# Graph attention and routed feed-forward on one core: node scores computed as rows, half of the normalised rows written by ScalarE, and the last routing batch shared by VectorE and GpSimd

## What was changed

Start. The score matmuls of a block now hold the two columns of the attention vector and move 512 columns of the transposed input, so that two rows of scores come out; ScalarE copies them from PSUM, and TensorE transposes them back, 128 nodes at a time. Thirteen tiles (4 before) are transposed on TensorE, the other twelve (21 before) are loaded transposed. VectorE normalises the even tiles, ScalarE the odd ones from a shift that VectorE computes; each block's store also waits for ScalarE. Three weight loads and the sums of `w_self` come later.

Last routing batch. Of its six chunks of three pairs GpSimd makes two and VectorE four. The ring of one-hot buffers has 18 places (6 before) in a region of its own. The last four steps of the gates and the ten of the expert table are put between VectorE's one-hots; the expert totals have a signal of their own, behind that of the ranks. TensorE's filler matmuls in this stage are fewer.

```diff
 X_LOADS = ((0, 1), (1, 2), (3, 4), (7, 6), (13, 6), (19, 6))
-BY_PE = 4
-XT_LOADS = ((BY_PE, 9), (13, 12))
+BY_PE = 13
+XT_LOADS = ((BY_PE, TILES - BY_PE),)
...
-ROUTE_RING = 2
+ROUTE_RING = 6
+BY_POOL = 2
+POOL_CONSTS = 13
+TABLE_STEPS = 10
...
+TOTALS_AT = 64
...
-        hot_row, o = carve(xg_words, 0, [ROUTE_RING * CHUNK, 2 * P], fp16)
-        assert o <= RING * TR
...
+        hot_row, o = carve(late, o, [ROUTE_RING * CHUNK, 2 * P], fp16)
+        hot_cell, o = carve(late, o, [ROUTE_RING * CHUNK, HALF_CELLS], fp16)
...
-            x_first_load(1)
-            x_first_load(2)
+            for n in range(1, 5):
+                x_first_load(n)
             xT_first_load(0)
-            x_first_load(3)
-            x_first_load(4)
-            xT_first_load(1)
             x_first_load(5)
...
             for n, (a, m) in enumerate(BLOCKS):
                 sp.wait_ge(z_ready, 2 * (n + 1))
+                sp.wait_ge(hn_by_act, min(2 * (n + 1), TILES // 2))
                 sp.dma_start(ztab[a:a + m, :].rearrange("(t p) c -> p t c", p=P), rows[:, a // P:(a + m) // P, :])\
                     .then_inc(z_stored, 16)
...
+            pool.wait_ge(for_pool, 2)
+            last_b = len(ROUTES) - 1
+            for i in range(CHUNKS_OF[last_b] - BY_POOL, CHUNKS_OF[last_b]):
+                pool.wait_ge(token_psum, chunk_no(last_b, i) - ROUTE_RING + 1)
+                for pair_at, j, at in chunk(last_b, i):
+                    nc.gpsimd.tensor_scalar(hot_row[:, at, :], iota_h, row_of[:, pair_at:pair_at + 1], None, ALU.is_equal)
+                    last = nc.gpsimd.tensor_scalar(hot_cell[:, at, :], iota_h[:, 0:HALF_CELLS], cell_f[:, pair_at:pair_at + 1],
+                                                   token_id[:, j:j + 1], ALU.is_equal, ALU.mult)
+                last.then_inc(pool_consts, 1)
...
+            def s_rows_copy(n):
+                a, m = BLOCKS[n]
+                act.wait_ge(s_rows_psum, n + 1)
+                if n >= 2:
+                    act.wait_ge(s1_psum, n - 1)
+                nc.scalar.activation(s_rows[0:2, n % 2, 0:m], ps[5 + n % 2][0:2, 0:m], ACT.Copy).then_inc(s_rows_ready, 1)
+
+            def hn_other(t):
+                act.wait_ge(shift_ready, t // 2 + 1)
+                nc.scalar.activation(rows[:, t, 0:C], x_all[:, t, :], ACT.Identity, bias=shift[:, t:t + 1],
+                                     scale=rstd[:, t:t + 1]).then_inc(hn_by_act, 1)
...
-            for t in range(0, TILES, 2):
-                if t < BY_PE:
-                    raw_T_copy(t)
-                    raw_T_copy(t + 1)
-                root(t, min(t + 2, TILES))
+            for t in range(0, TILES + 3, 2):
+                if t < TILES:
+                    root(t, min(t + 2, TILES))
+                for i in (t, t + 1):
+                    if i < BY_PE:
+                        raw_T_copy(i)
+                if t >= 4 and t % 4 == 2 and (t - 6) // 4 < len(BLOCKS):
+                    s_rows_copy((t - 6) // 4)
+                if 2 <= t < TILES + 1:
+                    hn_other(t - 1)
+            for n in range((TILES + 2 - 6) // 4 + 1, len(BLOCKS)):
+                s_rows_copy(n)
...
-                transposed(ps[t], x_all[:, t, :]).then_inc(raw_T_psum, 1)
-
-            def s_of(t):
-                n = t * P // G
-                if t < BY_PE:
-                    pe.wait_ge(raw_T_ready, t + 1)
-                else:
-                    pe.wait_ge(xT_first[columns_in[t]], 16)
-                if t * P % G == 0 and n >= 2:
+                if t >= 4:
+                    pe.wait_ge(raw_T_ready, t - 3)
+                transposed(ps[t % 4], x_all[:, t, :]).then_inc(raw_T_psum, 1)
+
+            def s_rows_of(n):
+                a, m = BLOCKS[n]
+                for t in range(a // P, (a + m) // P):
+                    if t < BY_PE:
+                        pe.wait_ge(raw_T_ready, t + 1)
+                    else:
+                        pe.wait_ge(xT_first[columns_in[t]], 16)
+                if n >= 2:
+                    pe.wait_ge(s_rows_ready, n - 1)
+                for c in range(KC):
+                    last = mm(ps[5 + n % 2][0:2, 0:m], att_v[:, c, :], xT[:, c, a:a + m], start=(c == 0), stop=(c == KC - 1))
+                last.then_inc(s_rows_psum, 1)
+
+            def s_back(n):
+                a, m = BLOCKS[n]
+                pe.wait_ge(s_rows_ready, n + 1)
+                if n >= 2:
                     pe.wait_ge(z_ready, 2 * (n - 1))
-                at = 2 * (t - n * KG)
-                for c in range(KC):
-                    last = mm(ps[5 + n % 2][:, at:at + 2], xT[:, c, t * P:(t + 1) * P], att_v[:, c, :],
-                              start=(c == 0), stop=(c == KC - 1))
-                if t % KG == KG - 1 or t == TILES - 1:
-                    last.then_inc(s1_psum, 1)
+                for i in range(m // P):
+                    last = tr(ps[4 + 3 * (n % 2)][:, 2 * i:2 * i + 2], s_rows[0:2, n % 2, i * P:(i + 1) * P], ident[0:2, 0:2])
+                last.then_inc(s1_psum, 1)
...
+            done = 0
             for t in range(1, BY_PE):
                 raw_T(t)
-            pe.wait_ge(centred, 1)
-            for t in range(TILES):
-                s_of(t)
+                if t == KG:
+                    pe.wait_ge(centred, 1)
+                if t % KG == 0:
+                    s_rows_of(done)
+                    if done:
+                        s_back(done - 1)
+                    done += 1
+            for n in range(done, len(BLOCKS)):
+                s_rows_of(n)
+                s_back(n - 1)
+            s_back(len(BLOCKS) - 1)
...
             def route_rest(first):
                 for b in range(first, len(ROUTES)):
                     rank_of(b)
-                    stay_busy(20)
-                    for i in range(CHUNKS_OF[b]):
+                    stay_busy(8)
+                    own = CHUNKS_OF[b] - (BY_POOL if b == len(ROUTES) - 1 else 0)
+                    for i in range(own - 1):
                         tokens_of(b, i)
                         stay_busy(3)
-                stay_busy(10)
+                        if i and own + i - 1 < CHUNKS_OF[b] - 0:
+                            tokens_of(b, own + i - 1)
+                            stay_busy(3)
+                    tokens_of(b, own - 1)
+                    stay_busy(3)
+                stay_busy(3)
                 slots_of()
                 stay_busy(30)
...
                 if b == len(ROUTES) - 1:
-                    totals = ps[5][:, RANK_AT + RB * E:RANK_AT + (RB + 1) * E]
+                    last.then_inc(rank_psum, 1)
+                    totals = ps[2][:, TOTALS_AT:TOTALS_AT + E]
                     mm(totals, ones[:, 0:P], seen, start=True, stop=False)
                     last = mm(totals, ones[:, 0:P], prefix[:, :, n - 1], start=False, stop=True)
                 last.then_inc(rank_psum, 1)
 
             def tokens_of(b, i):
-                pe.wait_ge(onehot_ready, chunk_no(b, i) + 1)
+                by_pool = i - (CHUNKS_OF[b] - BY_POOL) if b == len(ROUTES) - 1 else -1
+                if by_pool >= 0:
+                    pe.wait_ge(pool_consts, POOL_CONSTS + by_pool + 1)
+                else:
+                    pe.wait_ge(onehot_ready, chunk_no(b, i) + 1)
                 for q, j, at in chunk(b, i):
                     last = mm(ps[1][0:HALF_CELLS, 0:2 * P], hot_cell[:, at, :], hot_row[:, at, :], start=(b == 0 and q == 0),
-                              stop=(b == len(ROUTES) - 1 and q == 2 * (ROUTES[b][1] - ROUTES[b][0]) - 1))
+                              stop=(b == len(ROUTES) - 1 and q == (CHUNKS_OF[b] - BY_POOL) * CHUNK - 1))
                 last.then_inc(token_psum, 1)
...
-            def link(ins):
-
+            def linked(ins):
                 count[0] += 1
                 ins.then_inc(chain, 1)
+
+            def settled():
                 dve.wait_ge(chain, count[0])
+
+            def link(ins):
+
+                linked(ins)
+                settled()
...
+            def shift_of(u):
+                t = 2 * u + 1
+                dve.wait_ge(rstd_ready, u + 1)
+                v.scalar_tensor_tensor(shift[:, t:t + 1], mv2a[:, t, 0:1], -1.0, rstd[:, t:t + 1], ALU.mult, ALU.mult)\
+                    .then_inc(shift_ready, 1)
...
                 for t in mine:
                     if t:
                         norm(t)
+                    if t == 2:
+                        att_centred()
                 if u:
                     inv_std(u - 1)
                 for t in mine:
                     mean_var(t)
-                if u == 1:
-                    att_centred()
+                if u and 2 * u - 1 < TILES:
+                    shift_of(u - 1)
                 if u == 2:
                     dve.wait_ge(ones_set, 1)
                 if u:
-                    for t in range(2 * u - 2, min(2 * u, TILES)):
-                        hn_of(t)
-                if u >= 4 and u % 2 == 0:
-                    s_scaled(u // 2 - 2)
```

(163 more changed lines are left out.)

## The program it belongs to

```python
def layernorm(x): return (x - mean(x)) / sqrt(var(x) + 1e-5)

def gnn(h, w, src, dst, W_self, W_func, W_att):      # 3125 nodes x 256, 53125 edges sorted by dst
    z = h @ W_func.T
    e = leaky_relu(concat([z[src], z[dst], w]) @ W_att.T)    # slope 0.01
    alpha = segment_softmax(e, dst)
    h_new = h @ W_self.T + segment_sum(alpha * z[src], dst)
    return h + relu(where(degree > 0, h_new, h))

def ffn(x, router_w, w1, w2, w3):                    # 8 experts of 682, top 2
    gates = normalised_top2(softmax(x @ router_w.T))
    return sum_e gates[e] * (silu(x @ w1[e].T) * (x @ w3[e].T)) @ w2[e].T

x = x + gnn(layernorm(x), ...)
x = x + ffn(layernorm(x), ...)
```

## The kernel as it stood

| what | value |
|---|---|
| time before, median of 3 runs | 1023.49 us (1023.33 to 1026.15) |
| profiled execution, its own time | 1021.92 us |
| its span in the profile | 1020.1 us |
| TensorE busy | 841.9 us (83%) |
| VectorE busy | 629.8 us (62%) |
| ScalarE busy | 444.9 us (44%) |
| GpSimd busy | 588.8 us (58%) |
| gathers of `ztab` (L853, GpSimd), 416 | 398.7 us busy, mean 958 ns, idle before them 159.4 us, of which 122.8 us "issue" |
| last store of `ztab` in the chain | 32.00 to 36.13 us, then the first gather |
| TensorE busy in 10 to 32 us, granted clock | 21.78 of 22.00 us, 1.00 |
| VectorE busy in 10 to 32 us | 18.77 us |
| VectorE busy in 607 to 627 us | 18.07 of 20.00 us |
| totals matmuls (L1334, L1335) in the chain | 0.32 and 0.44 us, from 612.65 us |
| TensorE busy in 700 to 1020 us, granted clock | 307.88 of 320.00 us, 0.99 |

### One profiled run, no edit

The page is one execution under the profiler, slowest core; times in us unless marked ns, Lnnn a source line. Parts: engine busy times, 40 slices in busy tenths (PEclk is TensorE's granted clock), DMA queues, the critical chain, the costliest instruction groups (busy, mean ns, idle before and its releaser), DMA issues.

```text
span 1020.1 us, 19279 instructions
## 1 busy us (share of the span) xinstructions
PE 841.9 (83%) x4478; PEld 700.7 (69%) x4479; DVE 629.8 (62%) x2247; ACT 444.9 (44%) x1020; POOL 588.8 (58%) x554
## 2 busy tenths in 40 slices
PE   7865969856766776677568968999999999999995
PEld 7512545545654665566456856899999999999994
DVE  7535565546656677766577869646566565656553
ACT  2123333554565446545644852343434343343331
POOL 1477777777777777777777002635365453645332
PEclk9877989987888789788878999999999999999998
DMA  9886766565554455555554235444343522222221
GB/s 310 272 283 197 219 177 199 139 205 147 148 143 133 137 149 143 133 149 137 142 147 131 62 111 165 122 101 83 85 96 66 128 39 42 42 38 41 37 42 21
DMA packets 81701, 131.61 MB, mean 129 GB/s; under 512 B 21404, under 2 KB 56737, under 8 KB 81137
## 3 DMA queue, kind: packets, MB, share of 16 engines
q0 software_dynamic: 30720, 69.90, 29.0%
q1 hardware_dynamic: 43705, 54.35, 17.1%
q10 hardware_dynamic: 7200, 6.56, 1.9%
HBM read 112.89 MB, written 17.86 MB: 128 GB/s over the span
## 4 chain that ended last, share of the span: by engine, by line
PE 64%; DVE 13%; DMA 7%; issue 6%; POOL 5%; DVEq 2%; ACT 1%; POOLq 0%; ACTq 0%; SPq 0%
PE bank L1480 20%; PE bank L1417 15%; PE bank L1526 8%; DMA early<-ztab,early 6%; POOL early L853 5%; PE bank L1378 4%; PE bank L1514 3%; PE bank L1533 3%; PE bank L1206 2%; PE bank L1286 2%; DVE acc L1990 2%; PE bank L1289 2%; PE bank L1252 1%; DVE early L1933 1%; PE bank L1186 1%
## 5 line engine op out<-in xcount | busy, mean ns | idle before, releaser
L853 POOL DMA_INDIRECT early<-ztab,early x416 | 398.7, 958 | 159.4 <-issue 122.8
L1480 PE MATMUL bank<-split_w,operands 128*128 x1344 | 246.6, 326 | 1.6 <-DVE operands L2132 1.3
L1417 PE MATMUL bank<-early,W 128*128 128x258 f32 x832 | 234.3, 434 | 4.1 <-DVE W L1967 3.6
L1480 PEld LDWEIGHTS bank<-split_w,operands 128*128 128x128 f32 x1344 | 210.0, 189 | 5.6 <-issue 3.5
L1417 PEld LDWEIGHTS bank<-early,W 128*128 128x128 f32 x832 | 172.5, 217 | 52.4 <-issue 21.8
L919 POOL DMA_INDIRECT xg<-ttab,slot_rows x56 | 58.4, 1043 | 220.5 <-DVE late L2173 149.3
L1081 ACT ACTIVATE W<-early 128x128 f32<-128x128 f32 x208 | 91.0, 484 | 124.7 <-PE bank L1417 115.7
L1378 PE MATMUL bank<-ident,early 128*16 128x128 f32 x104 | 24.2, 380 | 125.0 <-DVE early L1950 125.0
L912 POOL DMA_INDIRECT out_rows<-late,slot_rows x56 | 90.4, 1615 | 38.4 <-issue 14.7
L1378 PEld LDWEIGHTS bank<-ident,early 128*16 128x16 f32 x104 | 10.4, 120 | 136.7 <-DVE early L1950 133.4
L1161 ACT ACTIVATE late<-bank 128x384 f32<-128x384 f32 x56 | 27.4, 489 | 172.2 <-PE bank L1480 166.4
(11 more groups left out here) (253 smaller groups left out, 1386.0 us busy)
## 6 DMA issues: line engine op xcount, KB each, us to landing
W<-in_wt SPq DMA_DIRECT2D x26, 512.0 KB, 5.8
W<-in_experts SPq DMA_DIRECT2D x40, 266.5 KB, 2.8
early<-ztab,early POOLq DMA_INDIRECT x416, 2.8
W<-in_experts SPq DMA_DIRECT2D x3, 2132.0 KB, 9.0
early<-in_x SPq DMA_DIRECT2D x26, 128.0 KB, 2.2
early<-ztab SPq DMA_DIRECT2D x25, 128.0 KB, 2.7
early<-in_xt SPq DMA_DIRECT2D x25, 128.0 KB, 3.4
out_rows<-early ACTq DMA_DIRECT2D x25, 128.0 KB, 2.0
```

Source lines behind the costliest of these rows:

```text
L853: nc.gpsimd.indirect_dma_start(out=zg[:, k * KG + c, :], out_offset=None, in_=ztab, in_offset=bass.IndirectOffsetOnAxis(ap=src_here[:, k / ...
L1417: last = mm(ps[2 + k // 2 % 2][:, 0:ZR], prob_hot[:, k % 3, c * P:(c + 1) * P], zg[:, k * KG + c, :], start=(k % 2 == 0 and c == 0), stop= ...
L1480: last = mm(bank[:, 0:n], x[:, (k % 2 * KC + c) * P:(k % 2 * KC + c + 1) * P], split_w[:, bass.ds(at + (part + w + c * H), n)], start=(i = ...
```

## A guess before measuring

It took TensorE to bound the start and VectorE the last routing batch, with GpSimd's gathers pacing the stream and TensorE the experts: 1023.5 - 2.1 (start) - 3.2 (routing) = 1018.2 us, range 1013.5 to 1022.5.

## Timing with the edit

Change in run time: +0.51%.

| kernel | median us | lowest to highest | runs |
|---|---|---|---|
| before | 1023.41 | 1021.5 to 1026.15 | 6 |
| changed | 1029.2 | 1026.31 to 1029.43 | 6 |

The ratio is 1.0051, with a 95% interval of 1.0039 to 1.0064: slower by half a per cent. The profiled execution of the changed kernel took 1026.31 us (span 1024.5 us) and was the fastest of its six, so its trace shows 4.4 us of the 5.8 us.

The account below looks back on a forecast made before the run.

Parts of the forecast that it names:

- GpSimd's one-hots: Last routing batch: GpSimd makes its twelve one-hots within VectorE's 7 us, the condition for the 3.2 us gain.
- the routing term: Last routing batch: fewer VectorE pairs and totals matmuls off the path save about 3.2 us.
- The way to the other side: GpSimd's one-hots over 1 us each, TensorE waits 3.5 us longer, start gains nothing: about 1027 us; slower had 0.07.
- VectorE's saving: Last routing batch: six pairs less on VectorE at 0.41 us each save 2.5 us.
- The rest of the routing term: Last routing batch: totals matmuls off the path save 0.8 us; moved gates steps cost 0.5 us, hidden latencies return as much.
- TensorE's end: Start: TensorE's transposes and score passes end near 29.4 us instead of 31.7 us, a gain of about 2.3 us.
- the carry-through: Start to gather stream: an earlier first gather carries through almost whole to the time, 2.1 us.
- A pass of 512 columns: Start, TensorE's row scores: 0.45 to 0.55 us a pass, 25 passes, 11 to 14 us.
- 18 further transposes: Start, TensorE: nine more tiles to transpose, 18 x 0.27 = 4.9 us.

## Afterwards

### Why the prediction was wrong

It forecast 1018.2 us and a gain; the kernel took 1029.2 us (1.0051, interval 1.0039 to 1.0064) and lost.

**Main cause: GpSimd's one-hots, the step on which the routing term stood.** The prediction took off 3.2 us for the last routing batch "if GpSimd makes its twelve one-hots within VectorE's 7 us". They took 10.7 us. TensorE could only then add the last chunks, the expert stage started late, and VectorE idled 6.9 us. From the last logits to the first gather of tokens the changed kernel took 23.6 us, and without GpSimd's share 19.4 us. With the routing change alone the kernel took 1029.11 us (ratio 1.0045, interval 1.0032 to 1.0058), with the start change alone 1023.16 us (0.9987), and with all of the change but GpSimd's share set to none 1023.79 us (0.9996, 0.9983 to 1.0008). The way to the other side that the prediction named, over 1 us for each of GpSimd's instructions and about 1027 us, is nearly what happened, at 0.89 us each. Its price was worked out, while a slower kernel had a chance of 0.07 in all. No row of the kernel before had a GpSimd instruction of this kind, so "within 7 us" had nothing under it. The nearest rows, an iota of 128x256 (0.33 us) and a select of 128x128 (0.28 us), say less than half of what was measured.

**What the 4.2 us are made of.** Against the kernel without the share, the last one-hot came 1.9 us later. The other 2.3 us were TensorE's: behind the last one-hot it worked 3.6 us instead of 1.3 us. Of these, 1.28 us were a chunk of VectorE's, ready some 4 us before, that the new order had put behind GpSimd's, and three more fillers. The remaining 1.0 us fits the lower clock. The order itself was not tried apart from the share.

**Why GpSimd was slow: the instruction itself more than the contention.** After VectorE had gone idle at 623.2 us, one of 128x256 still took 0.91 us and one of 128x100 0.69 to 0.70 us, where VectorE takes 0.28 and 0.30 us, and starts one every 0.19 to 0.22 us. Six of each at that undisturbed pace are 9.7 us of the 10.7 us. The two forms differ by 156 elements and 0.21 us. If both cost the same per element, that is 1.3 ns an element and some 0.57 us of fixed cost, an estimate from these two durations. It is a weak one, as the shorter form does two operations and the longer one does one, and a whole select of 128x128 took 0.28 us in the same trace. The Trainium skill, GPSIMD Engine Reference, section 4.1 Engine selection, calls one-input elementwise work on GpSimd "roughly line-rate"; its section 3.1 names two software dispatch hops for each instruction. This trace doesn't agree with equal rates at this size: the ratio to VectorE's pace is 4.8 for 256 elements and 3.2 for 100. What part the dispatch has in that, no run here shows.

**Contention was there, but small.** VectorE's 128x100 one-hots had a mean of 382 ns beside GpSimd and 304 ns without, its 128x256 ones 283 and 278 ns. GpSimd's 128x256 took up to 1.21 us while VectorE worked. The Trainium skill, SBUF — State Buffer, section Who interferes with whom, says of a VectorE instruction in a 2-port mode and a GpSimd instruction that the later one fully blocks until the other ends. A full block of VectorE by each 0.7 to 0.9 us instruction isn't seen: it made twelve pairs and fourteen steps in 7.35 us, nearly all of it while GpSimd was busy, and its longest one-hot took 0.50 us. Whether these VectorE instructions run in a 2-port mode, no run here shows; if they do, the direction agrees and the size doesn't.

**VectorE's saving was mis-sized.** Six pairs less (a pair is one 128x256 and one 128x100 one-hot instruction) were to save 2.5 us. All 18 pairs with their interleaved steps took 8.8 us, twelve took 7.35 us beside GpSimd: 1.4 us. Twelve instructions of each form at the longer means above make 1.0 us, most of the missing 1.1 us, if their lengths count in full. The rest of the routing term, the totals off the path and the steps between the one-hots, was put at some 0.7 us and gave 0.5 us: without GpSimd's share the stretch from logits to tokens took 19.4 us, against 19.9 us before.

**The clock took about 1 us in this batch.** The prediction left it out of the sum. In the changed kernel the granted clock was 0.50 from 606 to 630 us, and the 3.6 us of TensorE work behind GpSimd's last chunk ran at that level. The kernel before, with 20 fillers behind the rank matmuls instead of 8 (matmuls whose result nobody uses), was back at 0.88 in 615 to 618 us. The count of fillers doesn't explain this alone: the kernel with the start change alone has 20 too and still had 0.52 from 615 to 620 us, and the one without GpSimd's share has 8 and was at 0.87 from 620 to 625 us. With 20 fillers again the list came 1.2 us sooner after the last logits, and the kernel took 1027.27 us (ratio 1.0032, interval 1.0015 to 1.0049), which the interval doesn't part from the changed kernel. Four of these 11 runs took 1023.9 to 1024.6 us and seven 1027.0 to 1031.1 us, and the trace is of the fastest; what parts the two groups is open, but the quick ones have the higher mean clock (0.912 to 0.913 against 0.903 to 0.911).

**The start: TensorE's end was close, in part by luck, and the carry-through was wrong.** A pass of 512 columns was put at 0.45 to 0.55 us and took 0.47 us (1.88 us for four). TensorE's part was to end near 29.4 us and ended at 28.8 us, with two terms off in opposite ways. Its 18 further transposes were put at 4.9 us and took 2.6 us (all 26 took 4.8 us, the 8 of before 2.2 us), and its waits for ScalarE's copies, put at nothing, took 3.2 us. From 20.9 to 28.3 us the chain ran through VectorE and ScalarE, so TensorE no longer set the end alone. The last store was issued at 29.51 us, 2.5 us earlier than before, where 2.3 us was forecast for TensorE's end.

The prediction also assumed that the store would take as long as before. In five traces with the new start the last store took 6.1 to 6.9 us to land, in two with the old start 4.1 and 5.3 us, and the first gather started at a mean of 36.4 us against 37.0 us. Before, the scores of the last four blocks were ready at 24.9, 27.7, 31.0 and 31.8 us, so each store had some time to itself; now they are ready at 26.2, 28.0, 28.9 and 29.0 us, with 1.16 MB (516, 516 and 129 KB) issued in the last 1.5 us, while no DMA moved anything from 20 to 22 us. Holding back the loads behind the stores left the last one at 5.57 us in one trace, so they are not the main reason. That the bunching is the reason remains likely but not shown, since no run spread the stores out. The forecast 2.1 us became about 1.3 us in the time, with an interval that ends at no gain.

**What stays open.** Of the 4.4 us in the two profiles 2.6 us lie between the last gather and the last logits, ahead of the batch. That stretch took 46.2 and 46.6 us in the two traces in which the granted clock was 1.00 from 590 to 600 us (the kernel before, and the changed one with 20 fillers), and 48.1 to 49.4 us in the six others (0.74 to 0.89), the kernel with the start change alone among them, which was not slower in time. So this goes with the clock; whether the change makes the lower level likelier isn't told by one trace of each. The last gather came 1.5 us earlier and the last logits 1.1 us later than before, so in this pair of traces none of the earlier start reached the batch. Also open is why the changed kernel without GpSimd's share, with both the earlier start and 0.5 us less in the batch, was no faster than the kernel before; half a microsecond each is below what the runs can tell.

### What to carry to other kernels

Before a helper engine gets part of a chain, measure one of its instructions at the size that it will have: a share is only worth its place if the helper ends first, and here a pair that took VectorE 0.41 us took GpSimd 1.6 to 2.0 us. Give it the part that isn't waited for last, and no more than fits: one chunk of three pairs cost nothing that the runs could tell, two cost 5 us. Look also at what the engine that waits has queued behind the late part, since ready work that stands there is late too. Where a compute stage that feeds stores is made shorter, look at the last store's landing as well as its issue: here 2.5 us at the last store's issue left 0.6 us at the first gather.

### What the runs showed of the hardware

- A GpSimd comparison with a scalar per partition, in fp16, with VectorE idle, took 0.91 us for 128x256; with a multiplication behind it, 0.69 to 0.70 us for 128x100. VectorE starts the same two every 0.19 and 0.22 us.
- Holding two columns and moving 512 takes 0.47 us for an fp32 pass at full clock; holding 128 and moving 2 took 0.215 us each, bound by the loads of 128x128 weights, which kept the weight load busy for 21.4 of the 21.5 us. So 2 x 3,200 columns took 12.8 us instead of 21.5 us.
- TensorE stood at half clock for over 20 us of the routing stage with 8 and then 3 fillers at a time between waits. With 20 fillers it came back to 1.00, and fell again to 0.66 in a 5 us window, after a wait of 3.4 us for GpSimd. The count of fillers is not the whole of it: with 8 and then 3, but all one-hots on VectorE, it was at 0.87 from 620 to 625 us.
